# Mixture with the full partition depth in two column halves, with smaller changes to the start, the second readings and the last strips

### What does this kernel compute?

```python
# layer 0: group norm, binarized 3x3 convolution
y = conv2d(sign(gn(x)), sign(w0), padding=1)
x = x + y
# layer 1: group norm, then
h = einsum('oc,bchw->bohw', w_in, gn(x))          # 64 -> 256 channels: the mixture
h = irfft2(rfft2(patches8x8(h)) * fft_params)
h = depthwise_conv3x3(h, w_dw)                    # 256 channels
x1, x2 = split(h, 2)
x = x + einsum('oc,bchw->bohw', w_out, gelu(x1) * x2)   # 128 -> 64: the projection
```

### What was edited?

`mix` now reads all 128 partitions and writes 64 of them in each matmul: the weights are laid out with zeros, so that the group p that isn't wanted adds nothing, and the number of matmuls of 256 columns goes from 4 to 8. The second readings of x for the statistics move from the strips 17 and 21 to the strips 3 to 13. The signs of the convolution's weights are made by VectorE in place of ScalarE. The first two and last two convolutions of the first image are issued singly, and the first needs only half of the first group's signs. In the last strips one tap of each of two strips goes from VectorE to ScalarE and GpSimd, and the order of the copies, projections and pixel matmuls is another.

```diff
-SLOTS_STATS = {0: (19, 20, 21), 1: (22, 23), 2: (24, 25), 3: (26,), 5: (27,), 9: (28,), 13: (29,), 17: (30,), 21: (31,)}
+SLOTS_STATS = {0: (19, 20, 21), 1: (22, 23), 2: (24, 25), 3: (26,), 4: (27,), 5: (28,), 6: (29,), 9: (30,), 13: (31,)}
...
-TAIL_ORDER = "0000000" "11111212122" "L2L2R2LRLRLRLLRRR"
+TAIL_ORDER = "000000" "1111212122" "L2L2R2LRLRLRLLRRR"
+def multiplied_twice(n):
+    return n in (TAIL, TAIL + 1)
+def closing_tap(n):
+    return ADDED_TAP - 2 if multiplied_twice(n) else ADDED_TAP - 1
...
-        w_in_sb = sb("w_in_sb", [128, 2 * HID])
+        w_in_sb = sb("w_in_sb", [128, 2, 2 * HID])
...
             def join(n):
...
+                if multiplied_twice(n):
+                    pool.wait_ge(joined_once, n - TAIL + 1)
+                    pool.wait_ge(tail_product_done, n - TAIL + 1)
+                    nc.gpsimd.tensor_tensor(second[:, :, :], tail_product, second[:, :, :], ALU.add).then_inc(joined, 1)
...
+            def first_sign():
+                act.wait_ge(centred, 1)
+                nc.scalar.activation(signs[:, 1:1 + PAIRS, 1:W + 1], strip_x(0),
+                                     ACT.Sign, bias=neg_mean[:, 0:1]).then_inc(first_signed, 1)
...
+            def multiply_again(n):
+                act.wait_ge(joined, n)
+                nc.scalar.activation(tail_product, window(n, 1, ADDED_TAP - 1, 0, PS), ACT.Copy,
+                                     scale=w_dw_sb[:, 1, ADDED_TAP - 1:ADDED_TAP]).then_inc(tail_product_done, 1)
...
-            act.wait_ge(conv_weights, 16)
-            nc.scalar.activation(w_conv[:, :], w0_sb, ACT.Sign).then_inc(conv_signs, 1)
             act.wait_ge(pool_cleared, 7)
-            sign_part(0)
+            first_sign()
+            sign_part(0, 1)
...
             def mix(n, q):
...
                 for i in range(2):
                     for p in range(2):
-                        last = nc.tensor.matmul(mixed_h[:, p, i, :], spectra[64 * p:64 * p + 64, n % 2, 2 * q + i, :],
-                                                w_in_sb[64 * p:64 * p + 64, :], start=True, stop=True)
+                        for half in range(2):
+                            last = nc.tensor.matmul(mixed_h[64 * half:64 * half + 64, p, i, :],
+                                                    spectra[:, n % 2, 2 * q + i, 64 * half:64 * half + 64],
+                                                    w_in_sb[:, p, :], start=True, stop=True)
                 last.then_inc(mixed, 1)
...
             for m in range(0, STRIPS, 2):
...
-                first_two(m)
+                if 0 < m < STRIPS - 2:
+                    first_two(m)
+                else:
+                    first_conv(m)
+                    first_conv(m + 1)
...
+            dve.wait_ge(conv_weights, 16)
+            nc.vector.tensor_scalar(out=negative, in0=w0_sb, scalar1=0.0, scalar2=None, op0=ALU.is_lt).then_inc(negative_done, 1)
+            dve.wait_ge(negative_done, 1)
+            nc.vector.scalar_tensor_tensor(out=w_conv[:, :], in0=w0_sb, scalar=0.0, in1=negative,
+                                           op0=ALU.is_gt, op1=ALU.subtract).then_inc(conv_signs, 1)
...
+    w_in = a["L1_conv_w_in"].T
...
-        "w_in": np.concatenate([a["L1_conv_w_in"].T] * 2, 0),
+        "w_in": np.block([[w_in, np.zeros_like(w_in)], [np.zeros_like(w_in), w_in]]),
```

More of the change, by code:

```diff
@@ L226, in preact_layers @@
         pick_sb = start_room[0:5 * PS, 2048:2048 + 128]
+        negative = gate[:, 0:w0_sb.shape[1]]
         zero_rows = turned[:, :, :].rearrange("p t f -> p (t f)").bitcast(BF16)[:, 0:BANK]
@@ L255, in tail_rows @@
             return sums[0][:, 0:4, :] if q else fresh[:, :, :]
+        side_rows = side[:, :].rearrange("p (r w) -> p r w", w=W)
         last_band = X[:, 0:5].rearrange("p k r w -> p (k r w)")[:, 0:4 * PS * (W + 2)].rearrange("p (g y x) -> p g y x", g=4, x=W + 2)
@@ L260, in preact_layers @@
         last_second = copied_h[:, 1].rearrange("p a b -> p (a b)").rearrange("p (y x) -> p y x", x=W)
+        tail_product = stat_x[:, 0]
         last_gate = filtered[:, 2].rearrange("p a b -> p (a b)")
@@ L290, in preact_layers @@
         signed = sem("signed")
+        first_signed = sem("first_signed")
+        negative_done = sem("negative_done")
         rstd_done = sem("rstd_done")
@@ L311, in preact_layers @@
         last_result = sem("last_result")
+        direct_result = sem("direct_result")
         seeded = sem("seeded")
@@ L316, in preact_layers @@
         joined = sem("joined")
+        joined_once = sem("joined_once")
+        tail_product_done = sem("tail_product_done")
         gated = sem("gated")
@@ L423, in _ @@
             sp.dma_start(w0_sb, w0).then_inc(conv_weights, 16)
-            for dst, src in ((pick_sb, pick), (fft_sb, fft), (w_out_sb[:, :], w_out), (w_in_sb[:, :], w_in),
+            for dst, src in ((pick_sb, pick), (fft_sb, fft), (w_out_sb[:, :], w_out), (w_in_sb[:, :, :], w_in.rearrange("c (p h) -> c p h", p=2)),
                              (w_dw_sb[:, :, :], w_dw.rearrange("(c p) t -> p c t", p=HID)), (w_band_sb[:, :], w_band),
@@ L437, in store @@
             def store(n):
-                sp.wait_ge(result_done, n + 1)
+                if n == TAIL + 2:
+                    sp.wait_ge(direct_result, 1)
+                else:
+                    sp.wait_ge(result_done, n + 1)
                 for p in range(2):
@@ L502, in join @@
                 pool.wait_ge(product_done, n + 1)
-                nc.gpsimd.tensor_tensor(second[:, :, :], product[:, :, :], second[:, :, :], ALU.add).then_inc(joined, 1)
+                nc.gpsimd.tensor_tensor(second[:, :, :], product[:, :, :], second[:, :, :],
+                                        ALU.add).then_inc(joined_once if multiplied_twice(n) else joined, 1)
+                if multiplied_twice(n):
+                    pool.wait_ge(joined_once, n - TAIL + 1)
+                    pool.wait_ge(tail_product_done, n - TAIL + 1)
+                    nc.gpsimd.tensor_tensor(second[:, :, :], tail_product, second[:, :, :], ALU.add).then_inc(joined, 1)
             def gate_part(n):
@@ L546, in _ @@
             gate_part(TAIL + 1)
-            residual(TAIL + 1)
             join(TAIL + 2)
@@ L557, in _ @@
                                     ALU.mult).then_inc(last_gated, 1)
+            residual(TAIL + 1)
         @block.scalar
@@ L596, in variance_part, with sign_part @@
                 nc.scalar.copy(variance, side[:, 0:1]).then_inc(side_free, 1)
-            def sign_part(g):
+            def sign_part(g, skipped=0):
                 b, k = divmod(g, STRIPS // 2)
@@ L609, in sign_part @@
                         act.wait_ge(conv_full, m - FIRST_CONVS + 1)
-                nc.scalar.activation(signs[:, 1 + PS * k:1 + PS * k + PS, 1:W + 1], group_x(g),
+                done = PAIRS * skipped
+                nc.scalar.activation(signs[:, 1 + PS * k + done:1 + PS * k + PS, 1:W + 1], group_x(g)[:, done:, :],
                                      ACT.Sign, bias=neg_mean[:, 0:1]).then_inc(signed, 1)
+            def first_sign():
+                act.wait_ge(centred, 1)
+                nc.scalar.activation(signs[:, 1:1 + PAIRS, 1:W + 1], strip_x(0),
+                                     ACT.Sign, bias=neg_mean[:, 0:1]).then_inc(first_signed, 1)
             def keep_conv(m):
@@ L782, in _ @@
                     pad_top(t)
-            side_rows = side[:, :].rearrange("p (r w) -> p r w", w=W)
             seed(TAIL)
@@ L790, in _ @@
             keep_pixels(LAST - 1, 0, 1)
+            keep_pixels(LAST - 1, 1, 0, side_rows)
+            keep_pixels(LAST - 1, 1, 1)
             seed(TAIL + 1)
-            keep_pixels(LAST - 1, 1, 0)
             keep_projection(TAIL - 1)
-            keep_pixels(LAST - 1, 1, 1)
+            keep_pixels(LAST, 0, 0)
+            keep_pixels(LAST, 0, 1, side_rows)
+            seed(TAIL + 2)
+            multiply_again(TAIL)
             gelu(TAIL)
[L796 to L799, removed]
+            keep_pixels(LAST, 1, 0)
+            keep_pixels(LAST, 1, 1, side_rows)
             multiply(TAIL + 1)
             pad_bottom(LAST)
+            multiply_again(TAIL + 1)
             keep_projection(TAIL)
             tail_gelu_part(TAIL + 1, 0)
-            keep_pixels(LAST, 1, 1)
             multiply(LAST)
@@ L840, in conv_pairs @@
                 _, s = place(m)
-                if m < FIRST_CONVS + 2:
+                if m == 0:
+                    pe.wait_ge(first_signed, 1)
+                elif m < FIRST_CONVS + 2:
                     pe.wait_ge(signed, min(m // 2 + 1 + m % 2, STRIPS // 2 * (m // STRIPS + 1)))
@@ L910, in pixels @@
                 else:
-                    pe.wait_ge(kept, 4 * n + 2 * q + c - (1 if n == LAST and q + c else 0))
+                    i = 4 * n + 2 * q + c
+                    pe.wait_ge(kept, i - (1 if i in (4 * LAST - 1, 4 * LAST - 2, 4 * LAST + 1, 4 * LAST + 2, 4 * LAST + 3) else 0))
                 for r in range(4):
@@ L942, in start_taps @@
```

(24 more changed lines are left out.)

### Where does the old version spend its time?

One profiled execution on the slowest core, in us unless ns is written; L12 is line 12 of the kernel. 1 busy time (PEld: TensorE's weight loads), 2 busy tenths in 40 slices (PEclk: granted clock), 3 DMA queues, 4 the chain that ended last, 5 costly groups with the idle time before them and its releaser, 6 DMA issues.

```text
span 896.4 us, 18702 instructions; the slowest of 8 cores (892.0 to 896.4 us)
## 1 busy us (share of the span) xinstructions
PE 859.1 (96%) x6831; PEld 525.3 (59%) x6831; DVE 819.2 (91%) x812; ACT 695.5 (78%) x1027; POOL 720.3 (80%) x376
## 2 busy tenths in 40 slices
PE   0989999999999999999999999999999999999996
PEld 0347665665666666566656665666566665666641
DVE  0564999998999999999999999999999999999998
ACT  4867887876878888887878788777787787788762
POOL 0000699997999999999999999999898988888875
PEclk9999999999999999999999999999999999999998
DMA  9999879899899989989898999878788888888865
GB/s 190 228 212 194 208 175 205 205 206 221 190 217 210 222 195 215 215 202 208 202 220 188 205 212 205 211 179 186 175 200 189 200 199 193 207 197 205 195 150 120
DMA packets 134494, 178.23 MB, mean 199 GB/s; under 512 B 19508, under 2 KB 102020, under 8 KB 134404
## 3 DMA queue, kind: packets, MB, share of 16 engines
q1 hardware_dynamic: 134116, 176.91, 88.8%
q10 hardware_dynamic: 288, 0.13, 0.1%
HBM read 26.06 MB, written 16.78 MB: 48 GB/s over the span
## 4 chain that ended last, share of the span: by engine, by line
DVE 49%; PE 36%; SPq 6%; issue 5%; DMA 3%; ACT 1%; ACTq 0%; DVEq 0%
DVE sums L1137 34%; PE sums L929 9%; PE fresh L914 8%; PE mixed_h L891 6%; DVE second L1137 5%; DVE gate L1137 5%; SPq L385 3%; DVE moments L1095 3%; PE side L873 2%; PE mixed_h L914 2%; PE side L961 2%; DMA band<-plane 2%; DVE mixed_h L1137 2%; PE sums L846 1%; SPq L418 1%
## 5 line engine op out<-in xcount | busy, mean ns | idle before, releaser
L1137 DVE SCALAR_TENSOR_TENSOR sums<-plane,w_dw_sb,sums 128x1024 f32<-128x1024 f32 (+1 forms) x558 | 593.4, 1104 | 10.7 <-PE sums L929 2.9
L496 POOL TENSOR_TENSOR filtered<-copied_h,gains 128x1024 f32<-128x1024 f32 x121 | 284.4, 2373 | 33.6 <-ACT copied_h L639 28.7
L929 PE MATMUL sums<-band,diagonals 128*32 128x512 f32 (+2 forms) x2064 | 218.9, 564 | 3.8 <-DMA band<-plane 3.5
L914 PE MATMUL fresh<-sq,filtered 128*128 128x128 f32 x1216 | 174.1, 286 | 0.0
L914 PEld LDWEIGHTS fresh<-sq,filtered 128*128 128x128 f32 x1216 | 147.2, 191 | 45.1 <-issue 44.2
L512 POOL TENSOR_TENSOR gate<-second,gate 128x1024 f32<-128x1024 f32 x63 | 149.2, 2368 | 8.6
L639 ACT COPY copied_h<-mixed_h 128x1024 f32<-128x1024 f32 x121 | 121.5, 1004 | 44.6 <-PE mixed_h L891 44.6
L503 POOL TENSOR_TENSOR second<-product,second 128x1024 f32<-128x1024 f32 x63 | 150.2, 2384 | 3.6 <-DVE second L1137 3.6
L891 PE MATMUL mixed_h<-w_in_sb,spectra 64*128 64x256 f32 x1024 | 145.2, 402 | 0.9 <-DVE filtered L1110 0.9
L891 PEld LDWEIGHTS mixed_h<-w_in_sb,spectra 64*128 64x128 f32 x1024 | 88.2, 186 | 87.1 <-issue 79.3
L929 PEld LDWEIGHTS sums<-band,diagonals 128*32 128x32 f32 (+1 forms) x2064 | 61.8, 109 | 130.4 <-issue 125.0
(11 more groups left out here) (105 smaller groups left out, 881.7 us busy)
## 6 DMA issues: line engine op xcount, KB each, us to landing
band<-plane SPq DMA_DIRECT2D x756, 130.0 KB, 3.0
band<-plane SPq DMA_DIRECT2D x240, 129.8 KB, 2.9
X<-in_x SPq DMA_DIRECT2D x64, 256.0 KB, 6.0
result<-X SPq DMA_DIRECT2D x56, 256.0 KB, 3.9
stat_x<-in_x SPq DMA_DIRECT2D x16, 256.0 KB, 6.4
band<-in_x SPq DMA_DIRECT2D x16, 256.0 KB, 7.2
result<-X SPq DMA_DIRECT2D x14, 128.0 KB, 2.5
X<-plane SPq DMA_DIRECT2D x12, 130.0 KB, 2.4
```

Of the source, the lines that this page charges most:

```text
L496: nc.gpsimd.tensor_tensor(filtered[:, u % UNITS, :, :], copied_h[:, u % 2, :, :], gains[:, :].unsqueeze(1).broadcast_to([128, 4, 2 * HID]) ...
L914: last = nc.tensor.matmul(bank[:, r, :], filtered[:, u % UNITS, 2 * (r % 2) + r // 2, HID * c:HID * c + HID], to_pixels, start=True, stop= ...
L929: last = nc.tensor.matmul(rows[QUAD * g:QUAD * g + QUAD, 0:there], diagonals[0:deep, 4 * dx + g, :], copies[0:deep, g, 4 * q:4 * q + there ...
L1137: nc.vector.scalar_tensor_tensor(out=goes, in0=window(n, c, tap, row, rows), scalar=w_dw_sb[:, c, tap:tap + 1], in1=there, op0=ALU.mult, o ...
```

### How long did it take before?

| | |
|---|---|
| time, median of 3 runs | 898.84 us (898.09 to 898.88) |
| profiled execution, its own time | 898.23 us |
| span of its slowest core, shown below | 896.4 us (the cores: 892.0 to 896.4 us) |
| TensorE busy | 859.1 us, 96% |
| VectorE busy | 819.2 us, 91% |
| GpSimd busy | 720.3 us, 80% |
| ScalarE busy | 695.5 us, 78% |
| granted TensorE clock, mean of the slowest core | 0.995 |

### Faster or slower?

Run time went up by 9.8%.

The changed kernel takes 987.73 us (median of 4 runs, 987.37 to 988.15), beside 898.86 us for the kernel before. The ratio is 1.0981, with a 95% interval from 1.0954 to 1.1008. Times and ratios in this document are of undisturbed runs alone, and a ratio can differ a little from the quotient of two medians.

The account below looks back on a forecast made before the run. The prediction took TensorE, without a gap in the steady loop, to set the pace: 98 us more for 126 longer mixtures, less 9 us for start, last strips and swallowed waits, gave 988 us, range 966 to 1006 us.

Parts of the forecast that it names:

- a mixture would take 1.85 us: Mixture in the steady loop: 1024 columns per half, at most twice 0.95 us, taken as 1.85 us in place of 1.07.
- The rival: Mixture: the change between tilings makes up most of its 1.07 us, so no longer; kernel about 894 us; faster, chance 0.04.
- each strip grows by what the mixtures grow by: Steady loop: TensorE has no gap, so each strip grows by its two mixtures' 0.78 us each.
- the sum of 98 us: Loop: some 126 of 128 mixtures lie where TensorE sets the pace, each costing 0.78 us more, 98 us.
- The few microseconds of swallowed waits: TensorE's waits: the longer matmuls swallow a few microseconds, part of the 9 us taken off.
- the start would give 1.5 us: First convolution: waits for half a group's signs, not two operations of 2.19 us in all; gain perhaps 1.5 us.
- the last strips would give part of 2.6 us: Last strips: two tap operations of 1.30 us leave VectorE, 2.6 us, of which GpSimd's longer joins take some back.
- the moved readings shouldn't show: Second readings of x, moved to other strips: no visible effect on the time; no size given.
- The 9 us taken off for start, last strips and waits: Whole kernel: gains at the start, in the last strips and from swallowed TensorE waits, 9 us off the added time.

### Why the prediction of a slower kernel came out, and where its terms did not

**The main cause is the mixture's columns on a TensorE without idle time.** The mixture put into the kernel before by itself gave 986.55 us, 86.8 us over the kernel before (ratio 1.0955, 1.0922 to 1.0988); the whole change gave 987.73 us. With the mixture put back and all else of the change kept, the ratio was 1.0033 (1.0020 to 1.0046). Before, two matmuls of 64 partitions ran at once, so that 512 columns passed one after the other in 1.07 us. After, the matmuls take all 128 partitions, half of the products are with zeros, and 1024 columns pass in 1.83 to 1.88 us. The Trainium skill's page "TensorEngine Tiling (Array Packing)", section "Key Properties", says that different tiles of the array can load weights and multiply in parallel; the traces agree for the matmuls, as the mixture cut into quarters of 64 x 64 took 1.02 us with 16 records, where 16 records of 128 x 64 took 1.83 us.

**That a mixture would take 1.85 us, by twice the projection's 0.95 us, held.** It took 1.83 us behind the projection and 1.88 us behind the taps. The way to it was right in part: of the projection's 0.95 us, 0.10 us went with the change of tiling behind it. Its 512 columns take 0.85 us, and a mixture takes 0.13 to 0.18 us beyond twice that. The rival, that the change of tiling and not the columns makes up most of a mixture, fell: behind a projection of its own tiling a mixture took 1.83 us, and as 4 matmuls without any column halves it took 1.83 us again, with half as many records.

**That each strip grows by what the mixtures grow by held in direction, but the sum of 98 us was too large.** A strip grew by 1.48 us (12.85 to 14.33 us) with a convolution in it and by 1.47 us without (12.01 to 13.48 us), where 2 x 0.78 = 1.56 us was reckoned. The step that failed is that only the mixture's length was counted as changing: the projection ahead of it now has the same tiling and fell from 0.95 to 0.85 us. Over the 63 strips from the first mixture to the last strip's first one, 42 of them with a convolution, that gives 42 x 1.48 + 21 x 1.47 = 93.0 us. TensorE's idle time between 70 and 845 us before, 775.00 - 770.03 = 5.0 us, was swallowed nearly whole (0.35 us from 70 to 900 us after). The few microseconds of swallowed waits, which were forecast, were right.

With one of these waits went a loss that was not reckoned. In the kernel before, TensorE stood 2.03 us for the copies of a band, and the taps behind that wait took 4.84 us (206.16 to 211.00) in place of 3.15 us. The row of the taps, and the busy times of a stretch in them with the granted clock (0.57, the third number from the end):

```profile
206.16 4.91 PE L929 MATMUL sums<-band,diagonals 128*32 128x512 f32 x32 [2.03 <-DMA band<-plane]
```

```profile
207.00:209.00 2.00, 2.00 (x16) 0.70 (x12) 1.58 (x2) 0.72 (x1) 2.00 (x2) 0.57 1.09 194
```

The clock was mostly at the lower of its two levels there, 1.2 GHz in place of 2.4. In the kernel after, without that wait, the same strip takes 14.33 us. The kernel with the mixture put back and the readings still moved shows it on four of its eight cores: behind waits of 2.8 to 4.0 us the taps took 4.66 to 4.84 us, with a granted clock of 0.51 to 0.70 in stretches of 3 us in them. So 93.0 - 4.65 - 1.69 = 86.7 us, beside 86.8 us read from the two traces for this stretch (60.5 to 849.91 us before, 60.0 to 936.21 us after).

**That the start would give 1.5 us held at the first convolution and failed at the loop of the slowest core.** On that core the first convolution began at 26.96 us in place of 28.53 us. But the mean of the second image then had to wait: TensorE stood 1.40 us before it (at 49.23 us), for ScalarE's sums of the last loads of x, where before it didn't stand. The first mixture of the loop came at 60.0 us in place of 60.5 us. There the gain was turned into a wait for a load. On the other seven cores this wait was 0.54 us at most, and in the mean of all eight the first mixture came at 58.7 us in place of 60.2 us; but the time of the kernel is that of its slowest core.

**That the last strips would give part of 2.6 us failed, with the sign.** Two tap operations of 1.3 us left VectorE, and each put a further addition of 2.38 us on GpSimd behind its join and ahead of its gate. ScalarE's product for it takes 1.13 us, and the first addition waited 1.91 us for that. GpSimd came onto the chain in VectorE's place. Among kernels with the same new mixture, the time from the last mixture's start to the end was 42.4 us with the old last strips and 43.8 us with the new ones, 1.4 us more. That the taps and not the new order of the last strips make these 1.4 us is argued from the chain; no run had one without the other.

**That the moved readings shouldn't show held in the kernel as changed.** There no core's TensorE waited for a band copy in the loop. With the mixture of before and all else of the change, the mean wait of TensorE for the band copies was 6.3 us with the readings moved and 3.3 us with the readings put back, beside 2.7 us before the change. With the longer mixtures that wait is gone. In the times of the two kernels (ratios 1.0033 and 1.0017, with overlapping intervals) the difference isn't settled.

**The forecast of 988 us met 987.73 us because two errors met.** The sum of 98 us was some 5 us too large, for the projection that got shorter. The 9 us taken off for start, last strips and waits were some 5 us too many: the waits with the slower taps behind one gave 6.3 us and the start 0.5 us, but the stretch from the last strip's first mixture to the end took 2.8 us more (46.5 to 49.3 us), half of it for that strip's own two mixtures, which the sum had left out, and half for the changed last strips. That the two errors are of one size is luck.

### What carries over to other kernels?

On a TensorE that is busy in every microsecond of the loop, count the columns that pass one after the other, not the matmuls: matmuls that each use half of the array's partitions and run in pairs already use the array. Filling them with zeros took a mixture from 1.07 to 1.83 us, and the change of tiling that it saved was worth 0.1 us. Before work is taken from one engine at the end of a kernel, look at what the engine that receives it takes for the same tile (here 1.13 us on ScalarE and 2.38 us on GpSimd for 1.3 us on VectorE) and whether it stands ahead of a gate there. An earlier start is only worth what the next load allows on the slowest core. And look at what a wait of TensorE costs behind its end, as the 2.03 us here were followed by taps that took 1.69 us more.

### What was not expected of the hardware?

A change of tiling has a price that can be read here. The pixel matmuls took 0.89 us behind a mixture of the same 128 x 128 tiling and 0.99 us behind a mixture in halves or quarters; the projection took 0.85 us with a mixture of its own tiling behind it and 0.95 us with another. Each time there is one change of tiling more, and each time it is 0.10 us. The Trainium skill's page "TensorEngine Tiling (Array Packing)", section "Key Properties", says that a change of tiling mode drains TensorE; the traces agree in that a change costs time, these 0.10 us. This price is small beside the 0.76 to 0.82 us that the zeros cost for each mixture. The mixture without column halves (976.5 us, one run) is 11 us faster than the one in column halves (987.7 us), although both pass 1024 columns; strips that are 0.15 us shorter make 9.5 us of it. The mixture without column halves also has half as many matmuls, and no run parts the effect of that from the effect of the tiling.
